# Moving three steps in the per-engine order of a two-layer attention-interaction kernel: the gathers on GpSimd, c on VectorE, and the fill's first exp on ScalarE

## The chip, the core and the metric

The kernel runs on one core of a Trainium2 chip. A core has TensorE (PE in the rows: matrix products, with its weight loads as PEld), VectorE (DVE), ScalarE (ACT) and GpSimd (POOL), and SyncE (SP), which here only issues DMAs (SPq). Each engine runs its own list of instructions in order, and they wait for each other through semaphores. The metric is the device time of one execution in microseconds (us), lower is better. Three runs of the kernel before took 2990.28, 2997.80 and 3000.40 us; their median, 2997.8 us, is the time before.

## The reference

A batch of 512 rows has 40 embedding fields of 32 numbers each, gathered by index from 40 tables. Two layers of attention-like interaction follow, then a small dense network.

```
for wq, wk, wv, cw in params:             # two layers, 200 outputs each
    phi   = einsum('bfk,bgk->bkfg', inputs * wk, res * wq)
    alpha = softmax(phi, axis=2)          # over the 40 fields f
    x     = (alpha * (inputs * wv).transpose(0, 2, 1)[..., None]).reshape(B, K, -1)
    res   = einsum('bkc,cj->bjk', x, cw[0])
    outs.append(res)
z = concat(outs, axis=1).sum(axis=-1)     # 400 features per row
y = relu(relu([z, dense] @ W1 + b1) @ W2 + b2) @ W3
```

In layer 0, g runs over the 40 fields as well; in layer 1, over the 200 outputs of layer 0.

## The kernel before

The 512 rows are worked off in 128 *quads* of 4 rows; 4 rows times 32 components fill the 128 partitions. A software pipeline runs one *turn* per quad. In turn t the engines work on several quads at once: layer 0 is prepared for quads t+2 to t+4, layer 1's exponentials are made for quad t, and the normalised products and their sums belong to quad t-1. Turns -5 to -1 fill the pipeline, turns from 128 on drain it. Every engine has a function `turn(t, u, ...)` that fixes its order by hand (u is the turn's parity, which picks one of two buffers); no scheduler changes it.

The names the steps need:

- **GpSimd** makes layer 0's logits (`make_phi0`, L423), then small products (`make_as`, `make_vsel`), then adds two exponential tiles (`add_pair`, L408, which waits for the second of ScalarE's five exp of the turn), then scales layer 0's exp twice (`scale_x0`, L413 and L416), which releases TensorE's transposes of it (L818). In 60 of the turns (2 to 21, 34 to 53, 66 to 85) it also issues two indirect DMAs (`fetch_some`, L371) that gather embeddings of the next 128 rows into the tile `stage`; these stand at the turn's end. In even turns they wait until ScalarE has emptied `stage`.
- **ScalarE** copies the turned layer-0 tiles out of PSUM (`keep_x0T`, L664 and L668), takes five exp of layer 1 (L681) and one of layer 0 (`exp_0`, L721, after the first of the five), copies `rec_bc` (L695), keeps layer 0's output (`keep_out0`, L687) and, at the end of each odd gathering turn, sorts the four gathered fields out of `stage` (`major_some`, L644, L645), for which they must have landed.
- **VectorE** takes the reciprocal of layer 1's sums (L523), multiplies four exp tiles by it (`norm`, L538: products 0 and 1, and later 2 and 3), sums layer 0's exp (L509), makes weights (L562), makes `c` from layer 0's output (`make_c`, L546) and shifts layer 0's logits (`shift0`, L592). `c` stands behind the fourth product.
- **TensorE** begins a turn with `z0_of` (L808), which waits for `keep_out0`; that waits for `c`. The transposes of layer 0 (L818) follow.
- **SyncE** stores `c` (L281) and loads it back in another layout (L288); behind these in its queue stand, once, the rearranging of layer 1's weights (L238, L243) after turn 2, and after each gathered 128 rows the storing of embeddings (L250).

After every gathered 128 rows (at the ends of turns 21, 53 and 85) the loop stops for TensorE to turn them and ScalarE to copy them (L802, L650). From turn 34 on, each turn also contracts one block of layer 1's output (`contract`, L879; L529 adds it up); such turns are called contracting turns below.

Of the kernel before, what the change touches and what calls it, by code (L numbers as in the profile page):

```python
# [34 lines left out]
def counts(n):  # L35

    return not isinstance(n, int) or n > 0


def live(t):  # L40

    return not isinstance(t, int) or 0 <= t < QUADS
# [6 lines left out]
def step_of(t):  # L49

    return not isinstance(t, int) or 0 <= t - LAG < XB * (CHUNKS - 1)
# [29 lines left out]
def cin_tower(nc, ids, tables, dense, wa, wq1, wd, cw0, cw1, w1, b1, w2, b2, w3, consts, x_scratch, out):  # L81
    with ExitStack() as ctx:
# [286 lines left out]
        def _(pool):  # L369
            def fetch(c, f, dst, done):  # L370
                pool.indirect_dma_start(out=dst, out_offset=None, in_=tables[f],  # L371
                                        in_offset=bass.IndirectOffsetOnAxis(ap=idx[:, c, f:f + 1], axis=0)
                                        ).then_inc(done, 16)
# [7 lines left out]
            def make_abc(t, u):  # L381
                pool.wait_ge(s["er_loaded"], t * 16 + 16)
                if counts(t - 1):
                    pool.wait_ge(s["x0_made"], t - 1)
                pool.tensor_tensor(abc[:, u, 0, :], er[:], w_row[:, 0, :], ALU.mult)
                pool.tensor_tensor(abc[:, u, 1:3, :], er[:].unsqueeze(1).to_broadcast([P, 2, F]),
                                   w_row[:, 2:4, :], ALU.mult).then_inc(s["abc_made"], 1)
# [7 lines left out]
            def make_vsel(t, u):  # L395
                if counts(t - 1):
                    pool.wait_ge(s["x_summed"], t - 1)
                n = KH * Q
                dst = vsel[:, u, :].rearrange("p (b x) -> p b x", b=NB)[:, :, 0:n * K].rearrange(
                    "p b (n c) -> p b n c", c=K)[:, :, :, 0:K:NB]  # L400
                pool.tensor_tensor(dst, e_f[:, bass.ds(t * NB, NB), :].unsqueeze(3).to_broadcast([P, NB, n, F8]),
                                   wm[:].unsqueeze(1).to_broadcast([P, NB, n, F8]), ALU.mult).then_inc(s["vsel_made"], 1)

            def add_pair(t, u):
                pool.wait_ge(s["exp_made"], t * 5 + 2)
                if counts(t):
                    pool.wait_ge(s["sums_made"], t)
                pool.tensor_tensor(pair[:], ex[:, u, :, 0, :], ex[:, u, :, 1, :], ALU.add).then_inc(s["pair_made"], 1)  # L408
# [10 lines left out]
            def make_phi0(t, u):  # L419
                if counts(t - 1):  # L420
                    pool.wait_ge(s["x0_turned"], t * 4 - 4)
                pool.wait_ge(s["abc_made"], t + 1)
                pool.tensor_tensor(x0[:, u, :].rearrange("p (g f) -> p g f", f=F),  # L423
                                   abc[:, u, 1, :].unsqueeze(2).to_broadcast([P, F, F]),
                                   abc[:, u, 0, :].unsqueeze(1).to_broadcast([P, F, F]),
                                   ALU.mult).then_inc(s["phi0_made"], 1)

            def fetch_some(t, u, chunk, i):

                done = EKF1 * (chunk - 1) + i  # L430
                if u == 0 and done:
                    pool.wait_ge(s["ekf_kept"], EKF0 + done)
                    pool.wait_ge(s["e2_kept"], EKF0 + done)
                for f in range(u * FETCH // 2, (u + 1) * FETCH // 2):
                    fetch(chunk, i * FETCH + f, stage[:, f, :], s["fetched"])

            def turn(t, u, fetched, chunk):
                if live(t + 4):
                    make_abc(t + 4, u)
                    make_phi0(t + 4, u)  # L440
                if live(t + 2):
                    make_as(t + 2, u)
                if live(t):
                    make_vsel(t, u)
                    add_pair(t, u)
                if live(t + 3):
                    scale_x0(t + 3, 1 - u)
                if fetched is not None:
                    fetch_some(t, u, *fetched)
                if isinstance(t, int) and 124 <= t < QUADS:  # L450
                    load_early(t)

# [27 lines left out]
        def _(dve):  # L480
# [61 lines left out]
            def make_c(t):  # L542
                dve.wait_ge(s["out0_made"], t + 1)
                if counts(t):
                    dve.wait_ge(s["c_stored"], t * 32)
                dve.tensor_tensor(c1[:], pO[:, 0:G], wq1_row[:], ALU.mult).then_inc(s["c_made"], 1)  # L546
# [8 lines left out]
            def make_w(t, u):  # L555

                dve.wait_ge(s["amax_made"], t + 1)
                if counts(5 * (t - 1)):
                    dve.wait_ge(s["phi_made"], t * 5 - 5)
                for h in range(KH):  # L560
                    n = F * KL
                    dve.scalar_tensor_tensor(  # L562
                        out=wphi[:, u, h * n:(h + 1) * n].rearrange("p (f k) -> p f k", k=KL),
                        in0=a_s[:, u, h * F:(h + 1) * F].unsqueeze(2).to_broadcast([P, F, KL]),
                        scalar=a_max[:, h:h + 1], in1=mask.unsqueeze(1).to_broadcast([P, F, KL]),
                        op0=ALU.subtract, op1=ALU.mult).then_inc(s["w_made"], 1)
# [9 lines left out]
            def low(t, u):  # L576
                dve.wait_ge(s["guard_step"], t * 4 + 2)
                dve.tensor_scalar(low0, abc[:, u, 1, :], ends[:, 1:2], None, ALU.mult).then_inc(s["guard_step"], 1)
# [9 lines left out]
            def shift0(t, u):  # L588
                dve.wait_ge(s["phi0_made"], t + 1)
                dve.wait_ge(s["guard_step"], t * 4 + 4)  # L590
                v = x0[:, u, :].rearrange("p (g f) -> p g f", f=F)
                dve.tensor_tensor(v, v, m0.unsqueeze(2).to_broadcast([P, F, F]),  # L592
                                  ALU.subtract).then_inc(s["phi0_shifted"], 1)

            def turn(t, u, fetched, chunk):
                step = chunk is not None and step_of(t)
                if live(t - 1):
                    rec_1(t - 1)
                if step:
                    add_z1(t, chunk)  # L600
                if live(t - 1):
                    norm(t - 1, 1 - u, 0)
                    norm(t - 1, 1 - u, 1)
                if live(t + 3):
                    sum_0(t + 3, 1 - u)
                    rec_0(t + 3)
                if live(t + 4):
                    ends0(t + 4, u)
                if live(t + 1):
                    max_a(t + 1, 1 - u)  # L610
                    make_w(t + 1, 1 - u)
                if live(t - 1):
                    norm(t - 1, 1 - u, 2)
                    norm(t - 1, 1 - u, 3)
                if live(t + 2):
                    make_c(t + 2)
                if live(t + 4):
                    low(t + 4, u)
                    guard0(t + 4, u)
                    shift0(t + 4, u)  # L620

            def prepare(c):
                pass
# [17 lines left out]
        def _(act):  # L641
# [77 lines left out]
            def exp_0(t, u):  # L719
                act.wait_ge(s["phi0_shifted"], t + 1)  # L720
                nc.scalar.activation(x0[:, u, :], x0[:, u, :], ACT.Exp).then_inc(s["exp0_made"], 1)  # L721
# [7 lines left out]

            def turn(t, u, fetched, chunk):  # L730
                step = chunk is not None and step_of(t)
                if live(t + 1):
                    keep_z0(t + 1)
                if live(t + 2):
                    keep_x0T(t + 2, step)
                if step:
                    keep_step(t)
                for r in range(Q):
                    if live(t):
                        exp_1(t, u, r)  # L740
                    if r == 0 and live(t + 3):
                        exp_0(t + 3, 1 - u)
                    if r == 0 and live(t - 2):
                        keep_xsum(t - 2)
                        if isinstance(t, int) and t >= QUADS:
                            move_rows(t - 2)
                    if r in (2, 3) and live(t - 1) and not last_quad(t - 1):
                        copy_rec(t - 1, r - 2)
                    if r == 2 and live(t + 1):
                        split_c(t + 1, 1 - u)  # L750
                if live(t + 2):
                    keep_out0(t + 2)
                if fetched is not None:
                    major_some(u, *fetched)
# [382 lines left out]
```

## Time and profile before

| | |
|---|---|
| median of three runs | 2997.8 us |
| profiled execution | 2985.58 us, span of its instructions 2983.7 us |
| granted TensorE clock, mean | 0.955 |
| busy share | PE 89%, PEld 71%, DVE 73%, ACT 57%, POOL 68% |
| chain that ended last, by engine | PE 29%, DVE 29%, issue 15%, POOL 11%, ACT 7%, DMA 6% |
| DMA | 68 GB/s over the span |

The span runs from the first to the last instruction; the 1.9 us by which the execution is longer lie around it. No engine is busy all the time, and the chain that ended last passes through all of them, so the reader should look at single turns: which wait repeats in each of them, and which turns are longer than the others.

### The profile page before, as it was taken

Reading aid. Unit: us, or ns where it says so; the run is one execution under the profiler, and the core shown is the slowest. Engines: PE = TensorE matmul, PEld = TensorE weight load, DVE = VectorE, ACT = ScalarE, POOL = GpSimd, SP = SyncE. Lnnn points to the kernel's source line nnn. Section 1 sums busy time; section 2 is a strip of 40 time slices with the busy share of each in tenths; the row PEclk is TensorE's granted clock in tenths of the full one; section 3 lists DMA queues with packets and bytes.
Section 4 is the critical chain, followed back from the end, with each engine's and each line's share of the span. In section 5 each row is a group of like instructions: output and inputs, shape, how many; then the busy total and the mean of one; then the engine's idle time right before and its main releaser. Section 6 shows DMA issues by size and latency. Waiting matters only on the chain.

```text
span 2983.7 us, 103244 instructions
## 1 busy us (share of the span) xinstructions
PE 2649.7 (89%) x42248; PEld 2114.8 (71%) x42248; DVE 2191.5 (73%) x2178; ACT 1691.8 (57%) x2240; POOL 2039.7 (68%) x1220
## 2 busy tenths in 40 slices
PE   0759889889999889889999989888999999999998
PEld 0647667767777777767777777777777777777766
DVE  1447777768887777777888777776888888888862
ACT  1435555556665555555666655555666666666651
POOL 6747776767777767666777677676777777777740
PEclk9979898899999999999999999998999999999999
DMA  3141111112122222222222222221222222222243
GB/s 86 31 119 52 44 51 47 49 55 57 51 65 62 60 65 62 57 63 72 72 69 69 59 66 60 59 65 51 89 66 68 73 69 66 69 69 67 68 122 93
DMA packets 204746, 196.78 MB, mean 66 GB/s; under 512 B 52745, under 2 KB 201705, under 8 KB 204666
## 3 DMA queue, kind: packets, MB, share of 16 engines
q1 hardware_dynamic: 197114, 186.38, 22.6%
q0 software_dynamic: 7168, 9.03, 1.3%
q8 instruction: 55, 0.90, 0.1%
q10 hardware_dynamic: 384, 0.26, 0.1%
q14 instruction: 25, 0.20, 0.0%
HBM read 141.22 MB, written 61.77 MB: 68 GB/s over the span
## 4 chain that ended last, share of the span: by engine, by line
PE 29%; DVE 29%; issue 15%; POOL 11%; ACT 7%; DMA 6%; SPq 1%; DVEq 1%; ACTq 1%; POOLq 0%
DVE ex L538 16%; DVE sum L509 6%; PE pF L866 5%; PE pF L818 5%; POOL x L416 4%; PE pSX L914 4%; PE pSX L847 4%; DMA stage<-tbl_dram,idx 4%; POOL x L413 3%; ACT x L721 3%; DVE wphi L562 3%; PE pO L891 3%; DVE rec L523 2%; PE pR L902 2%; PE pO L879 2%
## 5 line engine op out<-in xcount | busy, mean ns | idle before, releaser
L681 ACT ACTIVATE ex<-pF 128x1600 f32<-128x1600 f32 x640 | 964.7, 1507 | 743.5 <-PE pF L866 743.2
L538 DVE TENSOR_TENSOR ex<-ex,pR 128x2000 f32<-128x2000 f32 x512 | 1123.3, 2233 | 177.7 <-PE pR L902 128.4
L408 POOL TENSOR_TENSOR pair<-ex 128x1600 f32<-128x1600 f32 x128 | 460.1, 3594 | 547.0 <-ACT ex L681 547.0
L866 PE MATMUL pF<-xphi,wphi 32*128 32x200 f32 x10240 | 652.4, 368 | 146.7 <-ACT xqT L675 65.7
L891 PE MATMUL pO<-cw_sb,x0T 124*128 124x200 f32 (+1 forms) x3328 | 650.1, 347 | 1.3 <-ACT x0T L668 1.3
L866 PEld LDWEIGHTS pF<-xphi,wphi 32*128 32x128 f32 x10240 | 446.1, 193 | 286.0 <-issue 126.6
L891 PEld LDWEIGHTS pO<-cw_sb,x0T 124*128 124x128 f32 (+1 forms) x3328 | 571.8, 195 | 65.0 <-issue 62.9
L423 POOL TENSOR_TENSOR x<-abc 128x1600 f32<-128x1600 f32 x128 | 368.3, 2878 | 164.8 <-PE pF L818 158.1
L416 POOL TENSOR_TENSOR x<-x,abc 128x1600 f32<-128x1600 f32 x128 | 463.8, 3623 | 10.0
L914 PE MATMUL pSX<-ex,vsel 128*32 128x200 f32 x8192 | 446.5, 336 | 0.0
L523 DVE RECIPROCAL rec<-pSX 128x200 f32<-128x200 f32 x128 | 180.2, 1408 | 335.0 <-PE pSX L847 335.0
L413 POOL TENSOR_TENSOR x<-x,rec 128x1600 f32<-128x1600 f32 x128 | 368.8, 2882 | 19.9 <-DVE rec L516 13.3
L847 PE MATMUL pSX<-ex,sel 128*32 128x200 f32 x6144 | 340.1, 339 | 0.0
L914 PEld LDWEIGHTS pSX<-ex,vsel 128*32 128x32 f32 x8192 | 243.2, 110 | 80.7 <-issue 7.5
L509 DVE TENSOR_REDUCE sum<-x 128x40 f32<-128x1600 f32 x128 | 232.0, 1813 | 25.4 <-ACT x L721 25.4
L592 DVE TENSOR_TENSOR x<-x,pR 128x1600 f32<-128x1600 f32 x128 | 233.0, 1821 | 6.7 <-POOL x L423 2.1
L818 PE MATMUL pF<-cst,x 128*124 128x128 f32 (+1 forms) x1664 | 213.6, 281 | 25.6 <-POOL x L416 25.6
L847 PEld LDWEIGHTS pSX<-ex,sel 128*32 128x32 f32 x6144 | 163.5, 110 | 93.4 <-issue 62.0
L664 ACT COPY x0T<-pF 124x512 f32<-124x512 f32 x384 | 201.1, 594 | 45.9 <-PE pF L818 45.8
L562 DVE SCALAR_TENSOR_TENSOR wphi<-a_s,a_max,pR 128x640 f32<-128x640 f32 x256 | 214.1, 878 | 16.4 <-DVE a_max L552 0.2
L818 PEld LDWEIGHTS pF<-cst,x 128*124 128x124 f32 (+1 forms) x1664 | 192.4, 147 | 26.1 <-issue 20.0
L919 PEld LDWEIGHTS pSX<-ex,vsel 128*32 128x32 f32 x8192 | 179.3, 111 | 41.8 <-issue 0.6
(102 smaller groups left out, 2398.7 us busy)
## 6 DMA issues: line engine op xcount, KB each, us to landing
rec_bc<-r_rows SPq DMA_DIRECT2D x254, 200.0 KB
c_rows<-c SPq DMA_DIRECT2D x256, 100.0 KB
u<-c_rows SPq DMA_DIRECT2D x128, 200.0 KB, 2.4
cwq<-cw_b SPq DMA_DIRECT2D x96, 195.3 KB
x_scratch<-xsum SPq DMA_DIRECT2D x126, 125.0 KB, 3.2
xq<-x_scratch SPq DMA_DIRECT2D x96, 125.0 KB
r_rows<-rec SPq DMA_DIRECT2D x127, 50.0 KB, 1.9
e_rows<-ekf SPq DMA_DIRECT2D x8, 640.0 KB, 3.9
```

What stands on the lines that cost most here:

```text
L408: pool.tensor_tensor(pair[:], ex[:, u, :, 0, :], ex[:, u, :, 1, :], ALU.add).then_inc(s["pair_made"], 1)
L413: pool.tensor_tensor(v, v, rec0[:].unsqueeze(2).to_broadcast([P, F, F]), ALU.mult).then_inc(s["x0_scaled"], 1)
L416: pool.tensor_tensor(v, v, abc[:, u, 2, :].unsqueeze(1).to_broadcast([P, F, F]), ALU.mult).then_inc(s["x0_made"], 1)
L423: pool.tensor_tensor(x0[:, u, :].rearrange("p (g f) -> p g f", f=F), abc[:, u, 1, :].unsqueeze(2).to_broadcast([P, F, F]), abc[:, u, 0, :] ...
L509: dve.tensor_reduce(sum0[:], x0[:, u, :].rearrange("p (g f) -> p g f", f=F), AX_X, ALU.add).then_inc(s["sum0_made"], 1)
L538: dve.tensor_tensor(ex[:, u, b, :, :], ex[:, u, b, :, :], pR[:, b % 2, 0:KH * G].unsqueeze(1).to_broadcast([P, Q, KH * G]), ALU.mult).then ...
L681: nc.scalar.activation(ex[:, u, :, r, :], pF[:, :, 0:KH * G], ACT.Exp).then_inc(s["exp_made"], 1)
L818: ins = pe.transpose(pF[0:n, ch // 4, (ch % 4) * P:(ch % 4 + 1) * P], x0[:, u, ch * ROWS0:ch * ROWS0 + n], ident)
L847: ins = pe.matmul(pS[K * b:K * b + K, :], sel[:, h, :], src, start=(r == 2 and h == 0), stop=(r == Q - 1 and h == KH - 1), skip_group_chec ...
L866: ins = pe.matmul(pF[:, b, h * G:(h + 1) * G], wphi[K * b:K * b + K, u, n:n + P], xphi[K * b:K * b + K, u, h * G:(h + 1) * G], start=True, ...
L891: ins = pe.matmul(pO[:, 0:G], x0T[0:n, ch, :], cw0_sb[0:n, ch, :], start=(ch == 0), stop=(ch == NCH - 1))
L914: pe.matmul(pX[K * c:K * c + K, 0:G], w[:, h * Q + c, :], ex[:, u, b, c, h * G:(h + 1) * G], start=False, stop=False, skip_group_check=True)
```

## The change

Three functions that fix the order are edited. No operation is added or removed.

```diff
@@ GpSimd, turn @@
                 if live(t):
                     make_vsel(t, u)
+                if fetched is not None:
+                    fetch_some(t, u, *fetched)
+                if live(t):
                     add_pair(t, u)
                 if live(t + 3):
                     scale_x0(t + 3, 1 - u)
-                if fetched is not None:
-                    fetch_some(t, u, *fetched)
@@ VectorE, turn @@
+                filling = isinstance(t, int) and t < 0
+                if live(t + 2) and not filling:
+                    make_c(t + 2)
                 if live(t - 1):
                     norm(t - 1, 1 - u, 2)
                     norm(t - 1, 1 - u, 3)
-                if live(t + 2):
-                    make_c(t + 2)
                 if live(t + 4):
                     low(t + 4, u)
                     guard0(t + 4, u)
                     shift0(t + 4, u)
+                if live(t + 2) and filling:
+                    make_c(t + 2)
@@ ScalarE, turn @@
+                filling = isinstance(t, int) and t < 0
+                if filling and live(t + 3):
+                    exp_0(t + 3, 1 - u)
                 if live(t + 1):
                     keep_z0(t + 1)
...
-                    if r == 0 and live(t + 3):
+                    if r == 0 and live(t + 3) and not filling:
                         exp_0(t + 3, 1 - u)
```

On GpSimd, these are the first gathering turn (t = 2) and the head of turn 3; `abc`, `x`, `a_s`, `vsel` and `pair` are outputs of the functions above. Before:

```order
76 L393 TENSOR_TENSOR a_s<-ea,ws 128x80 [waits w_made,ea_loaded]
77 L401 TENSOR_TENSOR vsel<-e_f,wm 128x4x80 [waits x_summed]
78 L408 TENSOR_TENSOR pair<-ex 128x1600 [waits sums_made,exp_made]
79 L413 TENSOR_TENSOR x<-x,rec 128x1600 [waits rec0_made]
80 L416 TENSOR_TENSOR x<-x,abc 128x1600 [waits x0_scaled]
81 L371 DMA stage<-tbl_dram,idx 128x32 x2
82 L385 TENSOR_TENSOR abc<-er,w_row 128x40 [waits x0_made,er_loaded]
```

The same place after the change:

```order
76 L393 TENSOR_TENSOR a_s<-ea,ws 128x80 [waits w_made,ea_loaded]
77 L401 TENSOR_TENSOR vsel<-e_f,wm 128x4x80 [waits x_summed]
78 L371 DMA stage<-tbl_dram,idx 128x32 x2
79 L408 TENSOR_TENSOR pair<-ex 128x1600 [waits sums_made,exp_made]
80 L413 TENSOR_TENSOR x<-x,rec 128x1600 [waits rec0_made]
81 L416 TENSOR_TENSOR x<-x,abc 128x1600 [waits x0_scaled]
82 L385 TENSOR_TENSOR abc<-er,w_row 128x40 [waits x0_made,er_loaded]
```

The two gathers have moved past the addition and both scalings, to the place just behind `vsel`.

On VectorE, these are the last rows of turn 1, which has the order of all later turns. Before:

```order
59 L562 SCALAR_TENSOR_TENSOR wphi<-a_s,a_max,pR 128x640 x2
60 L538 TENSOR_TENSOR ex<-ex,pR 128x2000 x2
61 L546 TENSOR_TENSOR c<-pO,wq_row 128x200
62 L578 TENSOR_SCALAR pR<-abc,ends 128x40
63 L585 SCALAR_TENSOR_TENSOR pR<-abc,ends,pR 128x40
64 L592 TENSOR_TENSOR x<-x,pR 128x1600
```

The same place after the change (line numbers are larger by one):

```order
59 L563 SCALAR_TENSOR_TENSOR wphi<-a_s,a_max,pR 128x640 x2
60 L547 TENSOR_TENSOR c<-pO,wq_row 128x200
61 L539 TENSOR_TENSOR ex<-ex,pR 128x2000 x2
62 L579 TENSOR_SCALAR pR<-abc,ends 128x40
63 L586 SCALAR_TENSOR_TENSOR pR<-abc,ends,pR 128x40
64 L593 TENSOR_TENSOR x<-x,pR 128x1600
```

`c` now stands in front of products 2 and 3 instead of behind them.

## Rows read from the trace of the kernel before

**Rows 1.** Busy time in stretches: PE, PEld, DVE, ACT, POOL; clock, DMA share, GB/s

```profile
2400.00:2500.00 100.00, 97.60 (x1637) 78.13 (x1639) 84.40 (x85) 64.45 (x85) 72.17 (x41) 1.00 0.25 68
900.00:1340.00 440.00, 391.78 (x6244) 314.32 (x6242) 325.10 (x324) 251.71 (x342) 314.97 (x191) 0.94 0.23 62
```

**Rows 2.** Waits over the span: waiter, releaser: us in total, times, longest

```profile
POOL pair L408 <- ACT ex L681: 547.0, 127, 8.7
ACT ekf L644 <- DMA stage<-tbl_dram,idx: 140.1, 29, 5.1
PE pO L808 <- ACT out L687: 53.1, 108, 0.8
```

**Rows 3.** Instructions of VectorE: its reciprocal, once a turn; start, duration, [idle before]

```profile
238.80 1.41 DVE L523 RECIPROCAL rec<-pSX 128x200 f32<-128x200 f32 x1 [1.91 <-PE pSX L847]
...
607.96 1.41 DVE L523 RECIPROCAL rec<-pSX 128x200 f32<-128x200 f32 x1 [2.66 <-PE pSX L847]
...
682.88 1.41 DVE L523 RECIPROCAL rec<-pSX 128x200 f32<-128x200 f32 x1 [1.99 <-PE pSX L847]
...
862.38 1.41 DVE L523 RECIPROCAL rec<-pSX 128x200 f32<-128x200 f32 x1 [1.91 <-PE pSX L847]
...
923.00 1.41 DVE L523 RECIPROCAL rec<-pSX 128x200 f32<-128x200 f32 x1 [2.21 <-PE pSX L847]
...
1317.74 1.41 DVE L523 RECIPROCAL rec<-pSX 128x200 f32<-128x200 f32 x1 [2.12 <-PE pSX L847]
...
2110.12 1.41 DVE L523 RECIPROCAL rec<-pSX 128x200 f32<-128x200 f32 x1 [2.21 <-PE pSX L847]
...
2817.05 1.41 DVE L523 RECIPROCAL rec<-pSX 128x200 f32<-128x200 f32 x1 [2.12 <-PE pSX L847]
```

**Rows 4.** GpSimd and ScalarE at the end of an odd gathering turn

```profile
1053.62 3.63 POOL L416 TENSOR_TENSOR x<-x,abc 128x1600 f32<-128x1600 f32 x1
1057.39 0.98 POOL L371 DMA_INDIRECT stage<-tbl_dram,idx  x1
1058.67 0.94 POOL L371 DMA_INDIRECT stage<-tbl_dram,idx  x1 [0.30 <-issue]
1059.63 0.28 POOL L385 TENSOR_TENSOR abc<-er,w_row 128x40 f32<-128x40 f32 x1
...
1062.53 0.41 ACT L644 COPY ekf<-stage 128x128 f32 x1 [4.93 <-DMA stage<-tbl_dram,idx]
```

**Rows 5.** All engines at the change of two contracting turns without gathers

```profile
2465.57 3.63 POOL L416 TENSOR_TENSOR x<-x,abc 128x1600 f32<-128x1600 f32 x1
...
2468.83 0.36 DVE L546 TENSOR_TENSOR c<-pO,wq_row 128x200 f32<-128x200 f32 x1
...
2469.23 0.33 ACT L687 COPY out<-pO 128x200 f32<-128x200 f32 x1 [0.91 <-DVE c L546]
...
2469.60 0.52 PE L808 MATMUL pO<-cst,out 128*100 128x4 f32 x4 [0.52 <-ACT out L687]
...
2469.98 1.61 PE L818 MATMUL pF<-cst,x 128*124 128x128 f32 x13
```

**Rows 6.** GpSimd and VectorE around the addition, a plain turn without gathers

```profile
784.07 0.77 POOL L401 TENSOR_TENSOR vsel<-e_f,wm 128x320 f32<-128x320 f32 x1
...
785.04 4.38 DVE L538 TENSOR_TENSOR ex<-ex,pR 128x2000 f32<-128x2000 f32 x2 [1.05 <-PE pR L902]
...
788.05 3.58 POOL L408 TENSOR_TENSOR pair<-ex 128x1600 f32<-128x1600 f32 x1 [3.21 <-ACT ex L681]
...
789.35 1.81 DVE L509 TENSOR_REDUCE sum<-x 128x40 f32<-128x1600 f32 x1
```

**Rows 7.** SyncE's queue after turn 2, and ScalarE's longest wait

```profile
168.32 13.67 SPq L238 DMA_DIRECT2D cw_b<-cw_dram  x6
...
207.40 0.50 ACT L695 COPY pR<-rec_bc 128x400 f32<-128x400 f32 x1 [31.67 <-DMA rec_bc<-r_rows]
```

**Rows 8.** GpSimd in the fill, turn -2

```profile
85.36 2.88 POOL L413 TENSOR_TENSOR x<-x,rec 128x1600 f32<-128x1600 f32 x1 [1.18 <-DVE rec L516]
```

## The prediction

> **What bounds the kernel now.** I read the stretches first. Where nothing is gathered, TensorE is busy 97.6 of 100 us at a granted clock of 1.00, so a turn there is nearly TensorE's own work; across a stretch with gathers it is busy 391.8 of 440 us and the granted clock falls to 0.94 [rows 1]. So the gathering stretches lose time that the others don't. The waits say where: ScalarE waited 140.1 us in 29 places for the gathered tile `stage`, and TensorE 53.1 us in 108 places for ScalarE's copy of layer 0's output [rows 2].
>
> Then the turns themselves, by VectorE's reciprocal, which comes once in each [rows 3]. Plain turns without gathers: (862.38 - 682.88) / 9 = 19.94 us. Contracting turns without gathers: (2817.05 - 2110.12) / 35 = 20.20 us. With gathers: 607.96 - 238.80 = 369.16 us for 16 plain turns, 50.1 us more than 16 x 19.94; and 1317.74 - 923.00 = 394.74 us for 17 contracting turns, 51.3 us more than 17 x 20.20. The odd gathering turns whose wait lies inside these stretches number 8 and 9, so each costs 6.3 and 5.7 us.
>
> The reason is the place of the gathers. GpSimd issues them when its scaling has ended (1053.62 + 3.63 = 1057.25); the first of its next turn's products starts at 1059.63, so the two occupy 2.4 us. ScalarE needs the data at once, waits 4.93 us and sorts them from 1062.53 [rows 4], and only then does the copies for which TensorE's next turn waits.
>
> **Part 1, the gathers.** No operation is added; two issues of 2.4 us in all move in each of 60 turns. They land, as before, some 1062.53 - 1059.61 = 2.9 us after GpSimd is done with the second, but are issued before the addition, two thirds of a turn ahead of the sorting, so the wait of ScalarE goes. In the three stretches that is 50.1 + 51.3 + 51.3 = 153 us (the third, turns 67 to 84, has the form of the second and is counted like it). This is what the turns are longer by, not the wait alone: 26 waits at 140.1 / 29 = 4.83 us would be 126 us. The rest I put down to TensorE, which stands still meanwhile and then works at a lower granted clock. The Trainium skill (TensorE: Matmul & The Clock Gate, What's actually happening) says that the array's clock is throttled by default and that activity releases it; the 0.94 against 1.00 agrees. By the waits alone this term would be 126, by the turns 153; I take 153 and keep 126 as its lower end.
>
> What hides the 2.4 us in the new place is GpSimd's wait for ScalarE's second exp. In a plain turn GpSimd has done `vsel` at 784.84 and starts the addition at 788.05, 3.21 us later [rows 6]; over the span it waits 547.0 us there in 127 places, 4.3 us on average [rows 2]. So 0.8 us of cover is left over. The wait for an emptied `stage` in even turns comes along; it now stands after half a turn of other work, and ScalarE empties `stage` at the end of the turn before, so it is worth nothing. Behind the gathers on GpSimd only the addition and the scalings are queued, and TensorE waits for both.
>
> **At the three boundaries** the fourth such wait sits in front of TensorE's turning of the embeddings, and SyncE's storing of them, queued behind the load of `c`, delays the next turn. The three turns around the first take 682.88 - 607.96 = 74.92 us, 15.1 more than 3 x 19.94 [rows 3]. The turning and ScalarE's copy stay; the wait (4.8), the slow clock behind it and most of SyncE's delay go. Between 4.8 and 15.1 I take 10 for each, 30 in all (14 to 45).
>
> **Part 2, c in front of product 2.** At a turn's change `c` starts at 2468.83, right behind the two products, ScalarE copies at 2469.23, TensorE begins at 2469.60 after 0.52 us of waiting, and the transposes start at 2469.98 [rows 5]. Moved in front of the products, `c` ends 4.38 us earlier [rows 6], ScalarE copies right behind its fifth exp, and TensorE goes on without a pause. What is late next is GpSimd's second scaling, which releases the transposes: it ends at 2465.57 + 3.63 = 2469.20, and the transposes would start at 2469.98 - 0.52 = 2469.46, still 0.26 us later. VectorE has 1.91 us of idle time in front of its reciprocal even in the shortest turns [rows 3], which takes the 0.29 us (2469.11 after 2468.83 in its queue, an estimate from `c`'s 0.36) by which products 2 and 3 are later. So the wait is gained whole: 53.1 / 108 = 0.49 us per turn, and as the turns without it are those behind a gather wait, which get the short length too, some 119 turns x 0.49 = 58 us. From below: nothing beyond the 0.26 us of margin can be relied on, 30 us; from above 65.
>
> `c` does wait for TensorE's product of layer 0, and products 2 and 3 are now queued behind that wait. Before, the product had been done long when `c` came, but by how much the rows don't show. I count nothing; if it came too late by some tenths, these would be lost in each turn.
>
> **SyncE after turn 2.** The rearranging of weights, over 27 us of issuing, starts at 168.32, behind the load of `c`, and ScalarE's wait of 31.67 us ends behind it [rows 7]. With `c` 4.4 us earlier the block starts earlier by as much: 4 us gained (0 to 7).
>
> **Part 3, the fill.** In turn -2 GpSimd stands still 1.18 us for the reciprocal behind ScalarE's exp [rows 8], which stood behind copies though its input was ready. With the exp first this wait goes, here and in the turn after: 2 us. `c` behind the shift costs nothing there: it waits for TensorE at that point anyway, and the shift now runs in this wait.
>
> **Sum.** 153 + 30 + 58 + 4 + 2 = 247 us. From the profiled execution's 2985.6 us this leaves 2738.6. The median of the runs is 12.2 us above the profiled execution, so I forecast 2751 us. With all terms at their lower ends: 126 + 14 + 30 = 170, thus 2828; at their upper: 153 + 45 + 65 + 7 + 2 = 272, thus 2726.
>
> **Rivals.**
> 1. The addition comes late. The cover is 3.21 and the need 2.4 us, but the gathers now run beside VectorE's products and SyncE's loads of `rec_bc`. If they cost 1.8 us more, 1 us is lost in each of 60 turns: 2751 + 60 = 2811. For it: the margin is thin. Against: an issue takes 0.98 and 0.94 us also beside VectorE's short work at 1057.4 to 1059.6 [rows 4].
> 2. GpSimd's scaling takes the place of `c`: the transposes wait for it, and half of part 2 is lost: 2751 + 29 = 2780. For it: 0.26 us of margin. Against: GpSimd's chain starts from the second exp, which moves ahead with the turn.
> 3. The gathers do not land in time anyway, so that ScalarE waits as before: 2751 + 153 + 14 = 2918. Against: they have over 9 us, the landing took 2.9.
> 4. Slower than before: GpSimd's issues are held back while VectorE works. Both products run 785.04 to 789.42 and the sum to 791.16 [rows 6]. Held to the products' end, the addition starts at 789.42 + 2.4 = 791.82 instead of 788.05, 3.8 us late, 60 times: 226 us, which nearly eats the gain (2977). Held through the sum also it is 5.5 us late, 331 us: 3082. It becomes slower from 247 / 60 = 4.1 us per gathering turn. Nothing in the rows speaks for it: the scaling L416 runs 3.63 us beside VectorE's products. The Trainium skill (SBUF — State Buffer, Who interferes with whom) says that VectorE locks GpSimd out only with instructions in a two-port mode or with two inputs in SBUF; the products take one input from PSUM (`pR`), so by that rule they would not hold it, and the chance stays small. No run here shows an issue beside these products yet.
>
> **How the numbers follow.** The forecast has 0.76 (its own range 2730 to 2780), rival 1 0.11, rival 2 0.08, rival 3 0.03, rival 4 0.02. The range 2725 to 2810 takes in the forecast, rival 2 and the milder half of rival 1; outside lie about 0.12, and the ends stand near the sums of the terms' upper and lower bounds. A change of 0.3% (9 us) is about what a measurement of this kernel can tell. All cases but rival 4 are faster by more: faster 0.97, same 0.01, slower 0.02.
>
> **What would show it.** Right: ScalarE's waits for `stage` gone but for the four of the first gather; gathering turns as long as the others, 19.5 us plain and 19.7 contracting; a granted clock of 1.00 there; TensorE's wait for `out` gone; GpSimd's wait for the exp about 2.4 us shorter in gathering turns, but not zero; the long wait near 207 us ending some 7 us earlier. Wrong: an addition that starts right behind the gathers, TensorE waiting for the scaling L416, VectorE waiting for TensorE in front of `c`, or gathering turns still some 5 us longer.

## The result, and the profile after

The changed kernel takes 2738.9 us (median of four runs, 2736.2 to 2739.5), beside 2994.0 us for the kernel before (now the median of four runs): a ratio of 0.9146, 95% interval 0.9123 to 0.9170. The profiled execution took 2739.15 us, 246.4 less than the 2985.58 of the profiled execution before; the sum in the prediction was 247. That the two agree to 1 us is luck: as shown below, single terms were off by 5 us down to 8 us up, and these errors nearly cancel. The 12.2 us that the forecast of 2751 added, because the median before lay that much above its profiled execution, had no counterpart after: there the runs lie within 3.3 us of each other.

Lines of the kernel after are up to seven further down than before: the reciprocal is L524, `c` L547, ScalarE's copy of layer 0's output L691, its sorting L648, its copy of `rec_bc` L699, TensorE's transposes L815 and L825. First the stretches, with the columns of [rows 1]: one without gathers, and one of some 19 gathering turns.

```profile
2300.00:2400.00 100.00, 100.00 (x1673) 80.03 (x1675) 87.01 (x91) 65.25 (x88) 74.83 (x42) 1.00 0.26 70
800.00:1180.00 380.00, 380.00 (x6360) 304.91 (x6359) 328.74 (x328) 253.23 (x349) 319.82 (x196) 1.00 0.28 72
```

TensorE is busy the whole time in both, at a granted clock of 1.00; before it was 97.60 of 100 and 391.78 of 440 at 0.94. The chain that ended last, from the profile's page (shares of the span by engine), says the same in one line; before, TensorE had 29% of it:

```profile
PE 89%; POOL 3%; DVE 2%; DMA 2%; issue 1%; SPq 1%; ACT 1%; ACTq 0%; DVEq 0%; POOLq 0%
```

The waits of the kernel after (waiter, releaser: us in total, times, longest), beside [rows 2 and 7]:

```profile
POOL pair L408 <- ACT ex L685: 306.9, 127, 5.4
ACT ekf L648 <- DMA ex<-tbl_dram,idx: 49.3, 4, 18.6
ACT pR L699 <- DMA rec_bc<-r_rows: 33.5, 7, 27.6
PE pF L825 <- POOL x L416: 25.6, 4, 19.8
```

The 29 waits for `stage` are gone; the four of the first gather, which the fill makes into `ex`, remain. TensorE's 108 waits for layer 0's output are down to 2.0 us in all, and of its four waits for GpSimd's scaling L416 three lie in the fill (the fourth, 1.22 us behind turn 82, comes up at the end). GpSimd's wait for the exp fell from 547.0 to 306.9 us.

One gathering turn, from `vsel` to the change to the next turn, on GpSimd, VectorE, ScalarE and TensorE:

```profile
981.72 0.78 POOL L401 TENSOR_TENSOR vsel<-e_f,wm 128x320 f32<-128x320 f32 x1
982.61 0.98 POOL L371 DMA_INDIRECT stage<-tbl_dram,idx  x1
983.05 4.39 DVE L539 TENSOR_TENSOR ex<-ex,pR 128x2000 f32<-128x2000 f32 x2 [0.53 <-PE pR L909]
983.90 0.95 POOL L371 DMA_INDIRECT stage<-tbl_dram,idx  x1 [0.30 <-issue]
986.00 3.59 POOL L408 TENSOR_TENSOR pair<-ex 128x1600 f32<-128x1600 f32 x1 [1.16 <-ACT ex L685]
...
987.23 2.30 PE L898 MATMUL pO<-cw_sb,x0T 124*128 124x200 f32 x12
...
991.62 0.36 DVE L547 TENSOR_TENSOR c<-pO,wq_row 128x200 f32<-128x200 f32 x1
991.89 4.37 DVE L539 TENSOR_TENSOR ex<-ex,pR 128x2000 f32<-128x2000 f32 x2
992.64 3.64 POOL L416 TENSOR_TENSOR x<-x,abc 128x1600 f32<-128x1600 f32 x1
...
995.29 0.32 ACT L691 COPY out<-pO 128x200 f32<-128x200 f32 x1
995.50 0.45 ACT L648 COPY ekf<-stage 128x128 f32 x1
996.10 0.52 PE L815 MATMUL pO<-cst,out 128*100 128x4 f32 x4
996.47 1.62 PE L825 MATMUL pF<-cst,x 128*124 128x128 f32 x13
```

The two issues take 982.61 to 984.85 in GpSimd's old wait for the exp, and 1.16 us of that wait is left. The data have 995.50 - 984.85 = 10.6 us to land, a little over half a turn. `c` reads TensorE's product (L898), which ends at 989.53, 2.1 us before `c` starts. `c`, the copy, the sorting, the transposes L815 and the transposes L825 carry no bracket: none of them waits. The thin place is the scaling: it ends at 996.28, and the transposes that need it start 0.19 us later.

The reciprocals, once a turn, beside [rows 3]; between the first two lies the turn at the first boundary, the others belong to plain turns behind it:

```profile
545.20 1.41 DVE L524 RECIPROCAL rec<-pSX 128x200 f32<-128x200 f32 x1 [1.38 <-PE pSX L854]
570.48 1.41 DVE L524 RECIPROCAL rec<-pSX 128x200 f32<-128x200 f32 x1 [7.28 <-PE pSX L854]
589.84 1.41 DVE L524 RECIPROCAL rec<-pSX 128x200 f32<-128x200 f32 x1 [1.28 <-PE pSX L854]
609.32 1.41 DVE L524 RECIPROCAL rec<-pSX 128x200 f32<-128x200 f32 x1 [1.48 <-PE pSX L854]
628.69 1.41 DVE L524 RECIPROCAL rec<-pSX 128x200 f32<-128x200 f32 x1 [1.38 <-PE pSX L854]
...
667.54 1.41 DVE L524 RECIPROCAL rec<-pSX 128x200 f32<-128x200 f32 x1 [1.38 <-PE pSX L854]
706.39 1.41 DVE L524 RECIPROCAL rec<-pSX 128x200 f32<-128x200 f32 x1 [1.38 <-PE pSX L854]
```

A plain turn is now (706.39 - 628.69) / 4 = 19.42 us, a contracting one 19.65, with gathers or without. Longer are the turns at the boundaries (570.48 - 545.20 = 25.28 us here), turn 3 behind the rearranging of the weights (48.50 us) and turn 82 (20.97 us). The first two experiments below run the kernel with the gathers alone and with `c` alone. From the 127 distances between reciprocals, they and the kernel after compare like this (us against the kernel before; one profile each). A wait at the end of an odd turn lengthens the distance behind it:

| turns, by the reciprocals that bound them | after | gathers alone | c alone |
|---|---|---|---|
| 27 behind the odd gathering turns (in 26 of them ScalarE waited before) | -166.1 | -152.3 | -8.4 |
| 87 other steady turns | -47.7 | -0.1 | -47.6 |
| 9 around the three boundaries | -34.4 | -22.4 | -17.4 |
| turn 3, in front of which the weights are rearranged (the expectations call it turn 2) | -3.0 | +0.6 | -3.4 |
| the last 3 | +5.1 | +2.0 | +4.1 |

### The profile page after: what moved, and what is told of

It is laid out like the page before. It is cut to its first block, busy times and chain, and to the rows that moved or that the text cites. A ratio compares the mean times of both kernels' runs of the same rounds, so it can differ in the third digit from the quotient of the medians.

```text
span 2737.3 us, 103244 instructions
## 1 busy us (share of the span) xinstructions
PE 2573.4 (94%) x42248; PEld 2053.0 (75%) x42248; DVE 2189.8 (80%) x2178; ACT 1678.2 (61%) x2240; POOL 2041.7 (75%) x1220
## 4 chain that ended last, share of the span: by engine, by line
PE 89%; POOL 3%; DVE 2%; DMA 2%; issue 1%; SPq 1%; ACT 1%; ACTq 0%; DVEq 0%; POOLq 0%
PE pO L898 21%; PE pF L873 19%; PE pSX L854 13%; PE pSX L921 13%; PE pF L825 7%; PE pR L909 4%; PE pSX L926 3%; PE pO L886 3%; PE pO L815 2%; DVE rec L524 2%; POOL ex L371 1%; PE pF L838 1%; PE pO L1061 1%; POOL x L416 1%; POOL x L413 1%
## 5 line engine op out<-in xcount | busy, mean ns | idle before, releaser
L408 POOL TENSOR_TENSOR pair<-ex 128x1600 f32<-128x1600 f32 x128 | 459.9, 3593 | 306.9 <-ACT ex L685 306.9
L873 PE MATMUL pF<-xphi,wphi 32*128 32x200 f32 x10240 | 617.3, 355 | 36.3 <-ACT ex L685 35.3
L898 PE MATMUL pO<-cw_sb,x0T 124*128 124x200 f32 (+1 forms) x3328 | 635.0, 342 | 1.3 <-ACT x0T L672 1.3
L898 PEld LDWEIGHTS pO<-cw_sb,x0T 124*128 124x128 f32 (+1 forms) x3328 | 556.6, 191 | 62.4 <-issue 60.3
L873 PEld LDWEIGHTS pF<-xphi,wphi 32*128 32x128 f32 x10240 | 418.9, 185 | 176.2 <-issue 102.0
L416 POOL TENSOR_TENSOR x<-x,abc 128x1600 f32<-128x1600 f32 x128 | 464.2, 3626 | 10.0
L524 DVE RECIPROCAL rec<-pSX 128x200 f32<-128x200 f32 x128 | 180.2, 1408 | 244.8 <-PE pSX L854 244.8
L413 POOL TENSOR_TENSOR x<-x,rec 128x1600 f32<-128x1600 f32 x128 | 369.0, 2883 | 9.4 <-DVE rec L517 2.4
L825 PE MATMUL pF<-cst,x 128*124 128x128 f32 (+1 forms) x1664 | 212.6, 280 | 25.6 <-POOL x L416 25.6
L825 PEld LDWEIGHTS pF<-cst,x 128*124 128x124 f32 (+1 forms) x1664 | 190.3, 145 | 26.2 <-issue 21.5
```

What stands on the lines that cost most here:

```text
L413: pool.tensor_tensor(v, v, rec0[:].unsqueeze(2).to_broadcast([P, F, F]), ALU.mult).then_inc(s["x0_scaled"], 1)
L416: pool.tensor_tensor(v, v, abc[:, u, 2, :].unsqueeze(1).to_broadcast([P, F, F]), ALU.mult).then_inc(s["x0_made"], 1)
L825: ins = pe.transpose(pF[0:n, ch // 4, (ch % 4) * P:(ch % 4 + 1) * P], x0[:, u, ch * ROWS0:ch * ROWS0 + n], ident)
L873: ins = pe.matmul(pF[:, b, h * G:(h + 1) * G], wphi[K * b:K * b + K, u, n:n + P], xphi[K * b:K * b + K, u, h * G:(h + 1) * G], start=True, ...
L898: ins = pe.matmul(pO[:, 0:G], x0T[0:n, ch, :], cw0_sb[0:n, ch, :], start=(ch == 0), stop=(ch == NCH - 1))
```

## The experiments

**The gathers alone.** GpSimd's order as in the change, VectorE's and ScalarE's as before.

> Of the change only the gathers in front of the addition; c stays behind the fourth product, the fill is as before. Theory (the gathers and c are two causes that add up turn by turn): the gathering turns fall to the length of the other turns of the kernel before, 19.94 us (plain) and 20.20 us (contracting), which is 153 us, and the three boundaries lose some 22 to 30 us; TensorE keeps its wait for out (0.4 to 0.5 us in every turn). In all 175 to 183 us less: 2811 to 2819 us, 0.939 to 0.942 of the kernel before. Rival (the gathers' landing was hidden by something that c in front also cured, so that the gathers alone bring less): gathering turns stay over 20.5 us, time above 2840.

Measured: 2820.6 us (2815.5 to 2825.2), ratio 0.943 (0.940 to 0.946). The gathering turns are 19.90 and 19.99 us (plain) and 20.12 and 20.28 us (contracting), the lengths of those without gathers in the kernel before; the boundaries lost 22.4 us. TensorE's and ScalarE's waits for `c` stay, in the form of before:

```profile
ACT out L688 <- DVE c L547: 112.6, 125, 4.1
PE pO L809 <- ACT out L688: 58.2, 119, 1.7
```

So this term of the sum is right by itself, and the 119 places are the number that the prediction took for `c`.

**c alone.** In the steady turns only; GpSimd and the fill as before.

> Of the change only c in front of the third product in the steady turns; gathers behind the scalings and the fill as before. Theory: every turn that does not begin behind a wait for the gathers gets 0.54 us shorter, SyncE gets free earlier at turn 2 (3 us), ScalarE's waits for stage remain (29 of them, about 140 us); the turns behind such a wait gain nothing, since TensorE waits there for exp and not for out. About 95 turns x 0.54 = 51 plus 3 to 12: 2931 us, 0.979 of the kernel before (2926 to 2940). Rival (additive: c is worth 0.54 us in all 119 steady turns also beside the old gathers): 64 + 3 = 67 less, 2927, and then this run's gain and that of the gathers alone add up to the whole change's 255 us; by the theory they add up to about 12 us less.

Measured: 2909.8 us (2905.5 to 2913.5), ratio 0.972 (0.969 to 0.975), more than either said. The turns without a gather wait gained 0.54 or 0.55 us each, as both said. In the 27 turns behind the odd gathering ones 8.4 us came, between the theory's 0.5 (the one without a wait) and the rival's 27 x 0.54 = 14.6; with a gather wait in them these turns vary, the contracting ones from 23.9 to 27.3 us, so they don't settle it. What neither had is the boundaries: 17.4 us from `c` alone. The two parts overlap there (22.4 + 17.4 against 34.4 together), and fall short by 5.3 us in the 27 turns, so that the gains of the two profiles add up to nearly the whole change's is chance.

At the boundaries the rows point to SyncE's queue. Two turns behind a boundary ScalarE waits for `rec_bc`, which SyncE loads in the queue in which the storing of the embeddings and the store and load of `c` stand too. This is the wait after the second boundary with the gathers alone, and then in the kernel with both:

```profile
1271.87 0.50 ACT L696 COPY pR<-rec_bc 128x400 f32<-128x400 f32 x1 [3.33 <-DMA rec_bc<-r_rows]
```

```profile
1231.22 0.50 ACT L699 COPY pR<-rec_bc 128x400 f32<-128x400 f32 x1 [0.85 <-DMA rec_bc<-r_rows]
```

With `c` early the wait is 2.48 us shorter, and that turn falls from 21.65 to 19.69 us.

**The fill alone.**

> Of the change only the fill's part: ScalarE's first-layer exp first, VectorE's c last, in turns -5 to -1; the steady turns as before. Theory of the forecast: TensorE reaches the first steady turn 2 us earlier and stays so: 2992 us beside 2994, the reciprocal of turn 2 some 2 us earlier. Rival (the two microseconds are given back by TensorE's clock: it starts its first products earlier after the same short run-up and gets a lower granted clock for longer): first phi 2 us earlier, granted clock in 100 to 120 us some 0.74 in place of 0.88, and the reciprocals from turn 2 on within 0.5 us of the kernel before: 2994 us.

Measured: 2993.1 us in one run, beside medians of 2994 to 2997 before. TensorE's first phi starts at 105.94 in place of 108.53, and here the 2.6 us stay: the first reciprocal of a turn comes at 124.94 in place of 127.56. The same stretch in this kernel and in the kernel with the whole change:

```profile
100.00:120.00 20.00, 14.62 (x144) 11.72 (x142) 7.18 (x12) 10.17 (x12) 15.81 (x9) 0.91 0.12 31
```

```profile
100.00:120.00 20.00, 15.36 (x117) 12.68 (x116) 5.32 (x11) 8.67 (x11) 14.97 (x10) 0.74 0.09 24
```

Granted 0.91, the two microseconds are kept; granted 0.74, as in the one profile of the changed kernel, they are spent. The old fill shows the same spread (0.88 and 0.66 in two profiles). Eleven profiles, all but that with `c` in front of all four products, agree: with 0.88 to 0.91 granted in this stretch, six of them, the first reciprocal comes 19.0 to 19.1 us after the first phi, and with 0.66 to 0.83, the other five, 19.9 to 20.9 us. The first reciprocal stands at 127.56, 130.78 and 127.80 with the old fill and at 124.39 to 127.35 with the new, in eight kernels: 128.7 and 125.6 on average. The forecast of 2 us is about right, the rival describes what happens in some runs, and the whole kernel's time of one run can't show either.

**The gathers one place further back,** behind the addition.

```diff
-                if fetched is not None:
-                    fetch_some(t, u, *fetched)
                 if live(t):
                     add_pair(t, u)
+                if fetched is not None:
+                    fetch_some(t, u, *fetched)
```

> The changed kernel with the two gathers one place further back, between GpSimd's addition and its two scalings of x0. Theory (what the gathers are worth is their place in GpSimd's order, and behind the addition they now stand in front of the scalings that TensorE's transposes wait for): the gathers land in time (about 3 us after their issue, before ScalarE sorts them), but the last scaling ends about 2.3 us later, with a margin of 0.2 us before TensorE's transposes of x: some 2.1 us in each of the 60 gathering turns, 126 us: 2865 us, 1.046 of the changed kernel; TensorE's wait pF<-POOL x in those turns some 2 us each. Rival (GpSimd has slack over the whole turn and any place in front of the scalings will do): 2739 us, no such wait.

Measured: 2928.9 us (2925.8 to 2930.0), ratio to the kernel before 0.979 (0.976 to 0.982), which leaves a quarter of the change's gain. The place on GpSimd decides, as the theory said, and the wait has the expected length: 2.04 to 2.09 us in 55 gathering turns, 6.75 in turn 82. But those 55 turns are 3.4 us longer on average, not 2.1, and fall into two kinds: 14 are 2.19 to 2.24 us longer, 41 are 3.81 to 3.87. Three stretches at the change between two turns, of the longer kind, with the columns of [rows 1], show the rest:

```profile
1058.00:1061.50 3.50, 1.44 (x40) 1.13 (x32) 3.30 (x4) 0.60 (x3) 3.39 (x1) 1.00 0.28 76
1061.50:1064.50 3.00, 2.98 (x15) 2.93 (x15) 0.00 (x0) 1.53 (x3) 0.68 (x3) 0.55 0.02 7
1064.50:1070.00 5.50, 5.50 (x94) 3.75 (x92) 2.43 (x3) 3.16 (x5) 3.84 (x3) 0.94 0.04 9
```

TensorE stands still for about 2 us at the end of the first stretch and then works at nearly the lower of its two levels (0.55 on average, where 1.2 GHz would be 0.50); the 13 transposes take 2.80 us in place of 1.62; in the 14 shorter turns they take 1.63. The next three kernels take this up.

**More work in front of the addition,** of growing length, with the gathers in the new place. `extra` is a tile that nothing reads (its allocation and the reshaping of the operands are left out below; `wm 13 times` stands for `wm` repeated 13 times).

```diff
                     fetch_some(t, u, *fetched)
+                    pool.wait_ge(s["vsel_made"], t + 1)
+                    pool.tensor_tensor(extra, wm 13 times, wm 13 times, ALU.mult)
                 if live(t):
                     add_pair(t, u)
```

> The changed kernel, with one more GpSimd multiplication (1040 elements a partition, about 2.35 us by its own rate on vsel, 0.78 us for 320) between the gathers and the addition in the 60 gathering turns; its product is used by nobody. The addition's cover there, its wait for the second exp, is 0.94 to 1.24 us, and the last scaling has 0.19 us to spare before TensorE's transposes. So the scaling comes 0.95 to 1.2 us too late, 62 us in 60 turns. Theory 1 (TensorE is bound to GpSimd there, and a wait costs its own length): 2801 us, wait pF<-POOL x about 1.0 us in each gathering turn. Theory 2 (as the run with the gathers behind the addition showed for waits of 2.07 us, which made a turn 3.3 to 3.6 us longer: a wait also brings the granted clock down for some turns): up to 105 us, 2844 us, with a granted clock under 1.00 there. Rival (GpSimd has slack): 2739 us.

Measured: 2764.1 us (2761.2 to 2764.6). The multiplication took 1.93 us, not 2.35, so the wait is shorter by as much; with that, theory 1 stands at 62 - 60 x 0.42 = 37 us, and the gathering turns gave 34, of which 3.6 is turn 82 alone; that the whole is only 25 us longer comes from the start, turn 3, the boundaries and the last turns, which were some 8 us shorter in this profile. The wait costs its length and a little more (0.43 to 0.77 us a turn for 0.28 to 0.61, turn 82 apart), and the granted clock over 800 to 1180 us is 1.00.

```profile
1059.86 1.93 POOL L449 TENSOR_TENSOR extra<-wm 128x1040 f32<-128x1040 f32 x1
1061.74 3.59 POOL L409 TENSOR_TENSOR pair<-ex 128x1600 f32<-128x1600 f32 x1
1068.25 3.61 POOL L417 TENSOR_TENSOR x<-x,abc 128x1600 f32<-128x1600 f32 x1
1071.99 1.63 PE L831 MATMUL pF<-cst,x 128*124 128x128 f32 x13 [0.29 <-POOL x L417]
```

The addition has no wait left, and the delay passes through both scalings to TensorE undiminished. So a late addition, the prediction's first rival, would have cost its delay in each gathering turn.

The same with the numbers 20 and 26 in place of 13:

> As the run with one more multiplication in front of the addition in the gathering turns, but over 1600 elements a partition in place of 1040 (by the 1.93 us measured for 1040: 2.97 us). There TensorE's wait for the scaling was 0.29 to 0.61 us and the turns 20.04 and 20.22 us, so the wait is now 1.35 to 1.65 us. Theory 1 (a wait costs its length up to here, and a longer one brings the clock down): turns of 21.1 to 21.3 us if 1.4 us still leaves the clock alone, 22 to 23 us with a granted clock under 1.00 if not. Rival (what made the run with the gathers behind the addition longer than its waits was the later landing of the gathers, not the wait): 21.1 to 21.3 us here and 22.0 to 22.2 in the longer one, clock 1.00 in both.

> The same with 2080 elements (3.86 us): a wait of 2.2 to 2.5 us in each of the 60 gathering turns, as long as with the gathers behind the addition, but with the gathers issued early. Theory (TensorE's clock falls behind waits of this length): turns of 23 to 23.7 us with some of 22, granted clock about 0.95 over 800 to 1180 us, as there; about 2739 + 60 x 3.6 = 2955 us. Rival (the gathers' landing was the cause): turns 22.0 to 22.2 us, clock 1.00, 2739 + 60 x 2.4 = 2883 us.

Measured: 2823.0 and 2885.3 us, one run each. The multiplications took 2.86 and 3.67 us. One gathering turn's transposes of the first kernel, and of the second:

```profile
1061.30 1.63 PE L831 MATMUL pF<-cst,x 128*124 128x128 f32 x13 [1.22 <-POOL x L417]
```

```profile
1111.85 2.80 PE L831 MATMUL pF<-cst,x 128*124 128x128 f32 x13 [2.09 <-POOL x L417]
```

With the shorter one, the contracting gathering turns are 20.98 and 21.16 us behind waits of 1.22 and 1.31, 1.4 us longer, with a granted clock of 1.00 over 800 to 1180. The plain ones wait 1.43 to 1.53 us, less only behind a slow turn, and five of 18 are 22.8 us long, 3.3 us longer; the transposes of one of them took 2.45 us. With the longer one, the turns scatter from 20.5 to 23.6 us (turn 82 apart), and the granted clock of 800 to 1180 is 0.97:

```profile
800.00:1180.00 380.00, 352.98 (x5763) 281.41 (x5756) 297.83 (x295) 227.28 (x307) 337.07 (x185) 0.97 0.23 64
```

So such a wait brings the clock down, with the gathers landing early, and the rival falls: it wanted turns of 22.0 to 22.2 us at 1.00. Its total of 2883 us is met only by accident. My 2955 was too high since a slow turn lets GpSimd catch up, and the wait behind it is often shorter, 0.64 us at the least instead of 2.1; the mean wait is 1.79 us, and the mean turn 2.8 us longer.

**ScalarE's copy made late, c early.**

```diff
                 act.wait_ge(s["c_made"], t + 1)
+                if counts(t - 2):
+                    act.wait_ge(s["mult_made"], t * 4 - 8)
```

> The changed kernel, but ScalarE's copy of out, which reads c's product, also waits until VectorE's fourth product is made; c itself stays in front of the third, so SyncE still gets it early. Theory (what c in front is worth per turn is that TensorE's transposes of out no longer wait for ScalarE's copy): TensorE's wait for out is back at 0.4 to 0.5 us, and 119 turns get about 0.54 us longer: 64 us, 2803 us, 1.023 of the changed kernel. Rival (the turns got shorter because SyncE stores and loads c's rows earlier): 2739 us, no such wait. Half and half would stand at 2771 us.

Measured: 2800.8 us (2795.1 to 2802.6), 62 more than with the change, and the turns are 19.90/19.99 and 20.12/20.28 again. TensorE waits as it did before the change:

```profile
PE pO L817 <- ACT out L693: 58.5, 122, 0.8
```

That settles how `c` works in a steady turn: through TensorE's transposes of layer 0's output. What SyncE gets of it is still there (ScalarE's long wait in turn 3 is 26.2 us in this kernel, 31.67 before, and the turns after the boundaries keep 20.0 and 20.3).

**c in front of all four products.**

```diff
+                if live(t + 2) and not (isinstance(t, int) and t < 0):
+                    make_c(t + 2)
                 if live(t - 1):
                     norm(t - 1, 1 - u, 0)
...
-                if live(t + 2) and not filling:
-                    make_c(t + 2)
```

> The changed kernel with c still further in front, ahead of the first of the four products in place of the third. Theory (c reads TensorE's product of this turn, which is ready about 6.5 us after VectorE begins the first product, and all four products then stand behind that wait): TensorE's exp-product loop waits for VectorE in every steady turn, about 5 us or more, a turn of 24 to 26 us: 3250 to 3500 us, with VectorE's longest wait now c<-PE pO. Rival (VectorE has 20 per cent idle time and absorbs it): below 2760 us.

Measured: 3801.9 us in one run, 300 us above the range that I expected. A turn takes 27.5 to 29.3 us, not 24 to 26. VectorE waits 935.6 us for TensorE, in one turn like this:

```profile
1450.94 0.37 DVE L547 TENSOR_TENSOR c<-pO,wq_row 128x200 f32<-128x200 f32 x1 [7.12 <-PE pO L898]
...
1453.51 0.89 PE L921 MATMUL pSX<-ex,vsel 128*32 128x200 f32 x16 [0.99 <-DVE ex L539]
...
1462.07 1.56 PE L921 MATMUL pSX<-ex,vsel 128*32 128x200 f32 x16 [2.97 <-DVE ex L539]
```

The products come 7.12 us later, TensorE waits for them (0.99 and 2.97 us here) and works more slowly behind the longer wait (1.56 us for what took 0.89), and the mean granted clock falls to 0.905, so a turn loses 8 to 9.6 us. So the same idea, carried two products further forward, costs far more than the change gains. What makes the change work is that behind the first two products `c` waits for nothing, and this is what the prediction could not read from the rows of before.

**The weights rearranged one piece a turn,** a version past the change: the 14 DMAs behind turn 2 are issued in turns 3 to 16. Of the diff, the function that now lists the 14 pieces (`cw1_pieces`) is left out.

```diff
                 if live(t + 3):
                     load_ea(t + 3)
+                if piece is not None:
+                    sp.dma_start(*piece).then_inc(s["cw1_turned"], 16)
...
-            turn_cw1()
             sp.wait_ge(s["dense_kept"], 1)
             sp.dma_start(z0T[H:, 0, :], denseT[:]).then_inc(s["dense_moved"], 16)
-            loop(3, 22, None)
+            for i, piece in enumerate(cw1_pieces()):
+                turn(3 + i, (3 + i) % 2, None, piece)
+            loop(17, 22, None)
```

> The changed kernel, with the 14 DMAs that rearrange the second layer's weights issued one in each of turns 3 to 16, behind SyncE's load of ea, in place of all at once behind turn 2. Theory (ScalarE's one long wait for rec_bc, 27.65 us at turn 2, is SyncE standing behind these 14): turn 2 falls from 48.5 to about 19.5 us, the wait is gone, and the other turns keep 19.38 and 19.47: 29 us less, 2711 us, 0.9895 of the changed kernel. Rival (a piece a turn costs SyncE as much as all at once and makes rec_bc late by a little in each of the 14 turns): turn 2 is short but turns 3 to 16 are 1 to 2 us longer: 2725 to 2739 us.

Measured: 2706.5 us (2704.2 to 2707.2, five runs), ratio to the kernel before 0.9044 (0.9032 to 0.9056). Turn 3, the expectation's turn 2, falls from 48.50 to 19.47 us, 29.0 less, and turns 4 to 16 keep 19.38 and 19.47. ScalarE's waits for `rec_bc`, with all seven places that are left:

```profile
ACT pR L703 <- DMA rec_bc<-r_rows: 3.3, 7, 1.0
```

So the rival, 1 to 2 us more in each of these turns, falls. This is the fastest of the kernels here, 32 us below the change; by the two profiles, 3 of these 32 are the fill and the last turns.

## Why the prediction was right, by its steps

- **The gathers, 153 us:** 152.3 by themselves. To price them by the turns and not by the waits (126) was right; the runs with a wait of known length show why: a wait near 2 us in most cases costs TensorE's clock besides. The last section has rows of both.
- **The boundaries, 30 us:** 34.4 together, of which nine times 0.54 is `c`'s gain as in every turn, leaving 29.5. The size was right, the cause half so: the gathers alone gave 22.4, and the rest is `c`, through SyncE's queue, which the prediction had put down to the gathers.
- **c in front of the third product, 58 us:** 66.3, of them 47.7 in the 87 turns, 166.07 - 152.33 = 13.7 in the 27, and 9 x 0.54 = 4.9 at the boundaries. The step was right and its size a little low: what a turn gained is 0.05 us more than the mean wait that was counted, and it came in 123 turns, not 119. The margin of 0.26 us to GpSimd's scaling, of which the prediction relied on nothing beyond, is 0.19 us now, and was enough. `c` had its input 2.1 us in time, which was left open.
- **SyncE after turn 2, 4 us:** 2.5 (turn 3: 51.49 - 48.50, less 0.54 for `c`). The block starts at 163.53 and the copy behind the long wait at 202.50, 4.8 and 4.9 us earlier than in [rows 7]; the sign to look for had been some 7 us. Of these 0.9 had been gained before turn 3, which the prediction counted twice, and the rest of the turn behind the copy took 12.5 us in place of 11.5.
- **The fill, 2 us:** 0.2 in this profile, 3.1 on average over eleven; GpSimd's part came as worked out, and how much of it is kept goes with the granted clock of the next 20 us.
- **Not foreseen:** the last three turns are 5.1 us longer, where GpSimd loads the last layers' weights (TensorE waits 2.95 us there for its block of layer 1's weights). The other kernels lie between -1.1 and +5.1 there, so this is scatter of some us and no part of the change that I could show. With it the terms make 152.3 + 29.5 + 66.3 + 2.5 + 0.2 - 5.1 = 245.7 us; the profiles differ by 246.4.
- **The rivals.** The addition is not late (1.16 us of cover left, for 0.8 expected); the scaling does not take the place of `c`; the gathers land, though they are issued a little over half a turn ahead of the sorting and not two thirds; and the issues take 0.98 and 0.95 us, the second wholly beside VectorE's products, where before they took 0.98 and 0.94 [rows 4], so these products do not hold them. On this last point the rule that the prediction cited from the Trainium skill (SBUF — State Buffer, Who interferes with whom) agrees with the trace.

## What to carry to other kernels

Put an issue whose data are needed later into a wait that its engine has anyway, and measure that wait and the slack of what is queued behind it: here 2.4 us went into 3.2 and gained 153, while one place further back three quarters of the whole gain were lost. Price a stall by the length of the turns around it, not by the wait alone, since TensorE's clock can fall behind it (here 41 of 55 waits of 2.1 us cost 3.8 us). When everything steady is covered, look for the one long wait that is left; spreading 14 DMAs over 14 turns was worth 29 us more.

## What the runs showed of the hardware

| TensorE's wait in each gathering turn | turn longer by (turn 82 apart) | granted clock, 800 to 1180 us |
|---|---|---|
| 0.29 and 0.37 us | 0.46 and 0.53 us | 1.00 |
| 1.22 and 1.31 us | 1.38 and 1.47 us | 1.00 |
| 0.64 to 2.3 us, mean 1.8 | 0.8 to 4.1 us, mean 2.8 | 0.97 |
| 2.04 to 2.09 us | 2.2 us in 14 turns, 3.8 to 3.9 in 41 | 0.95 |

In these kernels waits up to 1.3 us cost their length and some 0.15 us. Of the waits of 2.04 to 2.09 us, 14 cost just this too; the other 41 cost some 1.6 us more, since the granted clock drops behind them to near its lower level. Between, at 1.43 to 1.53 us, five turns were hit, at 1.6 us each, and others not. Which of two equal waits is hit, no run here settles. In the kernel before, TensorE's own wait behind the sorting was 3.5 to 3.9 us in 18 contracting turns, and the 16 matmuls right behind it took up to 1.72 us, where they take 0.96 otherwise; this one stands behind the wait in [rows 4]:

```profile
1065.32 1.71 PE L866 MATMUL pF<-xphi,wphi 32*128 32x200 f32 x16 [3.78 <-ACT xqT L675]
```

One gather of the 120 is issued late, always the second of turn 82, in all twelve kernels, the one before among them (4.30 us there): in the changed kernel it starts 3.10 us after the first issue has ended, in place of 0.30, TensorE waits 1.22 us for the scaling, and the turn is 20.97 us long.

```profile
1758.53 0.94 POOL L371 DMA_INDIRECT stage<-tbl_dram,idx  x1 [3.10 <-issue]
...
1769.75 1.63 PE L825 MATMUL pF<-cst,x 128*124 128x128 f32 x13 [1.22 <-POOL x L416]
```

With the gathers alone, with the copy made late and with the weights spread, the same turn is 21.0 us long. What holds the issue stays open.
